# Three PSUM banks for the row scores and one for the weighted values, where both had two

## The edit

The row scores rotate through three banks by a unit count that runs on across batches, and a unit waits for the maximum of three units back. All groups accumulate in one bank `oT`; the first `weigh` of a group waits until the copy of the group before it is done, where it waited for the copy of two groups before. The number of banks stays 8.

```diff
-        s_ps = [ps(f"s_ps{i}", [P, S]) for i in range(2)]
+        s_ps = [ps(f"s_ps{i}", [P, S]) for i in range(3)]
...
-        oT = [ps(f"oT{i}", [P, 512]) for i in range(2)]
+        oT = ps("oT", [P, 512])
...
-                fn(oTs[:, g % 2], oT[g % 2][:], ACT.Copy).then_inc(ot_copied, 1)
+                fn(oTs[:, g % 2], oT[:], ACT.Copy).then_inc(ot_copied, 1)
...
-                vec.tensor_reduce(mx[:, q, h:h + heads], unit_view(s_ps[u % 2], heads, keys), AX_X, ALU.max
+                vec.tensor_reduce(mx[:, q, h:h + heads], unit_view(s_ps[(NU * b + u) % 3], heads, keys), AX_X, ALU.max
...
-                await_(pe, s_max, 2 * NU * b + 2 * (u - 1))
+                await_(pe, s_max, 2 * (NU * b + u - 2))
...
-                v = unit_view(s_ps[u % 2], heads, keys)
+                v = unit_view(s_ps[(NU * b + u) % 3], heads, keys)
...
-                    await_(pe, ot_copied, GROUPS * b + g - 1)
+                    await_(pe, ot_copied, GROUPS * b + g)
...
-                    last = mm(oT[g % 2][32 * n:32 * (n + 1), P * j:S], v_aug[par][:, j, GH * g + n],
+                    last = mm(oT[32 * n:32 * (n + 1), P * j:S], v_aug[par][:, j, GH * g + n],
```

## What the kernel has to compute

```python
xn = _layernorm(x)                                   # x: (16, 512, 256) float32
Q, K, V = relu(xn @ Wq + bq), relu(xn @ Wk + bk), relu(xn @ Wv + bv)
scores = einsum("bqhd,bkhd->bhqk", Qh, Kh) / sqrt(16)
scores = where(key_mask == 0, NEG, scores)
scores = where(tril == 0, NEG, scores)               # causal
attn = softmax(scores) * query_mask
out = einsum("bhqk,bkhd->bqhd", attn, Vh).reshape(B, T, U) + xn
attention = gamma * normalise(out) + beta
x = x + attention + experts(xn)                      # 8 routed, top 2, and 1 shared
```

## Baseline

| | before |
|---|---|
| median of 3 runs (lowest to highest) | 2267.55 us (2265.57 to 2269.82) |
| profiled execution, its span | 2266.18 us, 2264.2 us |
| TensorE busy over the span | 1897.7 us, 84% |
| VectorE busy | 1434.3 us, 63% |
| ScalarE busy | 1008.4 us, 45% |
| granted TensorE clock, mean | 0.936 |

### One profiled run, no edit

The page is one execution under the profiler, slowest core; times in us unless marked ns, Lnnn a source line. Parts: engine busy times, 40 slices in busy tenths (PEclk is TensorE's granted clock), DMA queues, the critical chain, the costliest instruction groups (busy, mean ns, idle before and its releaser), DMA issues.

```text
span 2264.2 us, 36846 instructions
## 1 busy us (share of the span) xinstructions
PE 1897.7 (84%) x13172; PEld 1374.7 (61%) x13172; DVE 1434.3 (63%) x3064; ACT 1008.4 (45%) x1935; POOL 1096.1 (48%) x880
## 2 busy tenths in 40 slices
PE   0478888898888888889819947999999999998886
PEld 0235544455454444455408846888888888887775
DVE  6577888888888888887554423444444444443765
ACT  0125555555555555546623313445545445543221
POOL 5444544544555445443227783444444444444775
PEclk9679999998999999999969978999999999999998
DMA  1765576677666766666136634444444444443665
GB/s 40 168 122 103 135 156 132 132 134 132 124 139 144 141 139 121 136 119 134 58 102 218 213 115 143 148 139 155 160 139 147 140 147 157 150 140 103 203 194 151
DMA packets 219929, 315.50 MB, mean 139 GB/s; under 512 B 18890, under 2 KB 180308, under 8 KB 213588
## 3 DMA queue, kind: packets, MB, share of 16 engines
q1 hardware_dynamic: 207508, 280.21, 49.8%
q0 software_dynamic: 12288, 33.57, 4.7%
HBM read 204.62 MB, written 109.08 MB: 139 GB/s over the span
## 4 chain that ended last, share of the span: by engine, by line
PE 32%; POOL 11%; issue 4%; DVE 2%; DMA 1%; DVEq 0%; POOLq 0%; SPq 0%
PE gu L1500 20%; PE yp L1516 11%; POOL expert_rows L1235 6%; POOL rows L1245 3%; PE xt L1489 2%; POOL w_raw L1245 1%; DVE sil L1349 0%; POOL w_up_l L1227 0%; DVE acc L1448 0%; DMA xr<-expert_rows 0%; DVE sil L1350 0%; DMA expert_results<-yo 0%; DMA rows<-expert_results,slot 0%; POOL w_dn_l L1227 0%; DMA expert_rows<-rows,slot 0%
## 5 line engine op out<-in xcount | busy, mean ns | idle before, releaser
L1500 PE MATMUL gu<-xc,w_up_h 128*128 128x512 f32 x1760 | 552.9, 395 | 42.4 <-DVE hf L1392 21.0
L419 ACT ACTIVATE pT<-st_ps 128x512 f32<-128x512 f32 (+1 forms) x704 | 384.5, 557 | 446.0 <-PE st_ps L840 401.4
L641 DVE TENSOR_REDUCE mx<-s_ps 128x1 f32<-128x512 f32 (+3 forms) x704 | 436.7, 637 | 98.4 <-PE s_ps L819 81.7
L817 PE MATMUL s_ps<-k_aug,q_aug 97*128 97x512 bf16 (+3 forms) x1024 | 295.9, 322 | 140.3 <-DVE mx L641 134.0
L1227 POOL TENSOR_TENSOR w_up_l<-w_raw,w_up_h 128x512 fp32r<-128x512 f32 x164 | 209.7, 1300 | 401.9 <-ACT w_up_h L1273 401.9
L1500 PEld LDWEIGHTS gu<-xc,w_up_h 128*128 128x128 f32 x1760 | 325.7, 190 | 123.5 <-issue 59.7
L1500 PE MATMUL gu<-xc,w_up_l 128*128 128x512 f32 x880 | 345.0, 392 | 0.0
L817 PEld LDWEIGHTS s_ps<-k_aug,q_aug 97*128 97x128 bf16 x1024 | 103.4, 102 | 326.5 <-DVE mx L641 248.5
L1278 ACT ACTIVATE sil<-gu 128x512 f32<-128x512 f32 x220 | 129.6, 589 | 379.1 <-PE gu L1500 378.9
L838 PE MATMUL st_ps<-q_aug,k_aug 99*128 99x512 bf16 (+3 forms) x1024 | 285.9, 312 | 12.5 <-ACT pT L419 12.0
L1392 DVE TENSOR_TENSOR hf<-sil,gu 128x512 f32<-128x512 f32 x220 | 151.0, 686 | 208.0 <-ACT sil L1278 207.9
(11 more groups left out here) (195 smaller groups left out, 3259.4 us busy)
## 6 DMA issues: line engine op xcount, KB each, us to landing
w_raw<-in_L_ffn_w_dram SPq DMA_DIRECT2D x117, 512.0 KB, 5.3
part_scr<-parts SPq DMA_DIRECT2D x64, 384.0 KB, 5.0
q_aug<-part_scr SPq DMA_DIRECT2D x192, 128.0 KB
k_aug<-part_scr SPq DMA_DIRECT2D x192, 128.0 KB
expert_rows<-zeros SPq DMA_DIRECT2D x32, 640.0 KB, 5.3
xr<-expert_rows SPq DMA_DIRECT2D x39, 512.0 KB, 3.8
expert_results<-yo SPq DMA_DIRECT2D x39, 512.0 KB, 3.3
x_sb<-in_L_attn_x_dram SPq DMA_DIRECT2D x16, 512.0 KB, 6.7
```

The source lines that it names most:

```text
L419: fn(pT[:, j % 2, h:h + heads, 0:w], unit_view(st_ps[u % 2], heads, w), ACT.Exp).then_inc(exp_done, 1)
L641: vec.tensor_reduce(mx[:, q, h:h + heads], unit_view(s_ps[u % 2], heads, keys), AX_X, ALU.max).then_inc(s_max, 2)
L817: mm(v[:, n], q_aug[par][0:ROWS_S, h0 + n, P * q:P * (q + 1)], k_aug[par][0:ROWS_S, h0 + n, 0:keys], start=True, stop=False)
L1500: last = mm(gu[m % 2][:, a], w_up[wpar][x][:, a, c, P * m:P * (m + 1)], xc[par][:, y, c], start=k == 0, stop=k == 3 * NC - 1)
```

## Expected

In attention TensorE and VectorE were taken as about equally loaded, neither full, each waiting for the other. 2267.5 - 55 (waits on the maxima) + 6 (waits on accumulator copies) = 2218 us, range 2180 to 2254.

## Measured

The kernel now needs 1.2% more time.

| | before | after |
|---|---|---|
| median (lowest to highest) | 2268.69 us (2265.57 to 2272.63, 6 runs) | 2295.51 us (2290.37 to 2299.83, 6 runs) |
| profiled execution, its span | 2266.18 us, 2264.2 us | 2294.92 us, 2293.0 us |
| granted TensorE clock, mean | 0.936 | 0.923 |

The changed kernel takes 1.0117 times as long, 95% interval 1.01 to 1.0134: 27 us slower, where 2218 us was forecast, 50 us faster.

The account below looks back on a forecast made before the run.

Parts of the forecast that it names:

- The gain of 55 us: In attention, a third score bank takes away 45% of TensorE's 121 us of waits on the maxima, 55 us.
- The other orders: Output rows after the normalising and projections after the low parts hold TensorE near VectorE's place; no size of its own.
- The clock: Some of the waits taken away comes back as TensorE clock, granted at 0.93 to 0.95; no separate size, inside the range.
- The single accumulator: First weighting of a group waits for ScalarE's copy of the group before: 0.1 us each, 64 times, 6 us added.
- The way to slower: VectorE sets the pace, the third bank only moves the wait to other orders, most copies exposed: 2290 us; slower 0.05.

## Looking back

### Why the prediction was wrong

**The main cause.** The longer lead of TensorE over VectorE, three units for two, gathered waits of TensorE into one stop of 2.6 us an iteration, before the second transposes (L788). Behind it TensorE ran at the lower of its two clock levels (granted 0.5, 1.2 GHz) in two places of the iteration where it has no slack: the first 6 us after the stop and the stretch from 31 to 40 us. With 12 matmuls that nobody reads put into that stop, behind a wait for the bank that they write, and nothing else changed, the kernel took 2257.0 us for 2295.5 us: where the low clock falls is worth 38 us. With the wait for the maxima put back to two units and all three banks kept, it took 2270.3 us; so it is the lead, not the banks, that makes the stop.

**The gain of 55 us was the step that failed.** The prediction took 45% of TensorE's 121 us of waits on the maxima off the time, 55 us, because one more unit of work covers a mean wait of 0.8 us. It counted waits by their number and size and took every us of wait that goes for a us of time; it did not ask who sets the pace where they stand. VectorE is busy 16.91 of 18 us in one stretch of the iteration; a TensorE that is further ahead there only waits later. Waits on the maxima did fall by 41 us (134.0 to 93.4), but 43 us came up before two other orders (6.8 to 30.6 us before the second transposes, 0 to 19.3 us before the transposes of the maxima). What the lead gives by itself is seen at full clock: 64.5 to 64.7 us an iteration in the changed kernel with its stop filled by matmuls that nobody reads, against 64.9 to 65.4 us in the kernel before with its own longest stop filled so, thus about half a us where 55 us over some 14 iterations would be 3.9.

**The other orders were named and not priced.** The prediction said that output rows and projections hold TensorE near VectorE's place. The order that did it is the second transposes at unit 7, which wait for the normalising that VectorE does behind the maximum of unit 5: there only the old lead of two units is left, and all that TensorE had won is given back at once. Moving these transposes one unit later brought the longest wait back to 0.8 us and the time to 2259.9 us.

**The clock had the wrong sign.** The prediction expected some clock back from fewer waits. The sum of these waits stayed (143.3 us for 140.8, those on the maxima and before the two kinds of transposes) and their pieces grew, and the mean clock went from 0.936 to 0.923. TensorE's busy time for the same matmuls rose by 21 us of the 28.8 us by which the span grew.

The cost of low clock hangs on its place. In the kernel before it lies where VectorE is the fuller engine (up to 6.8 us an iteration within the stretch where VectorE is busy 16.91 of 18 us) or where neither is full. With 20 matmuls that nobody reads put into its longest stop, the mean clock of ten iterations of the middle rose from 0.94 to 0.98 and they took 652.9 us for 652.4; the kernel took 2267.6 us against 2268.9 us. In the changed kernel with its stop filled, two iterations of one execution have the same mean clock, 0.92, and take 66.96 and 64.70 us; only the first has low clock at 30 to 37 us. So low clock costs in this kernel mainly where TensorE has no slack. At the end of the stretch where VectorE is the fuller engine, two iterations of the kernel before with its stop filled still took about 1 us more for 6.8 us of it.

The Trainium skill, "TensorE: Matmul & The Clock Gate", section "HAM oscillation — how this bites in real kernels", prices throttled time at half of it. A mean clock 0.04 higher over 652 us is 52 us less at the lower level, so by that price the ten iterations above would have won an estimated 26 us; they won none, and the measurement decides.

The Trainium skill, "TensorE: Matmul & The Clock Gate", section "A second HAM failure mode: psum-queue depth-cycling", tells of a kernel that cycles through PSUM banks and whose TensorE idles briefly between groups of matmuls, often enough for its clock to oscillate. Here cycling through three banks with the old lead cost nothing (ratio 1.0005), and the size and place of the stops decided.

**The single accumulator was near.** 6 us were set aside for the wait on its copy; alone it gave 2269.0 us against 2269.1 us, and 2.4 us of 37.7 us of copies were exposed in the changed kernel.

**The way to slower was half right.** The prediction named one, at 2290 us: VectorE sets the pace, the wait moves to other orders, and the copies of the accumulator are exposed. The wait did move. But the copies were not exposed, and there was no clock in it, so that its 2290 us lie close to the measured 2295.5 us is luck.

### What to carry to other kernels

Before a buffer is added to decouple two engines, list every other order between them and take the smallest lead it allows: the new lead is handed back there, and in one piece. Read a wait, and a stretch of low clock, by which engine is full in that stretch, since 6.8 us of low clock in an iteration were free, or nearly so, where VectorE was the fuller engine (16.91 of 18 us) and cost over 2 us where TensorE had no slack (66.96 us for 64.70). Where a stop of TensorE can't be avoided, move the order that makes it or break it up, and look afterwards where the low clock went.

### What was not expected of the hardware

- Work that nobody reads made a kernel faster: 12 matmuls, about 1.4 us, in each of 13 iterations took 38 us off the changed kernel, and left it 12 us faster than the kernel before.
- Filling one more stop, before unit 20, made it slower again, 2257.0 to 2280.4 us, at nearly the same mean clock in the profiled executions (0.942 and 0.94): the low clock moved from VectorE's stretch into the next one, where TensorE has no slack. The mean of a span does not tell what the clock costs. The changed kernel with its transposes one unit later shows it too: its five executions have a mean clock of 0.927 to 0.934 and a median of 2259.9 us, the kernel before 0.929 to 0.936 and 2269.05 us.
- The granted clock can repeat with the iterations. The changed kernel alternates between 66.8 and 69.7 us; with the transposes one unit later the profiled execution had three iterations of about 68 us and then 64.6 to 64.9 us in each that followed until the last. Executions of one kernel may differ by such a pattern, as with both stops filled (2267.27 us once, 2277.25 to 2283.88 us else); that is not shown, as one execution of each kernel was traced. What makes the clock fall after one stop of about 2 us and not after another stays open.
